# A conditioned transformer block on one core: gelu in its PSUM bank, h parts from there, xhat on ScalarE, down one group behind

**Trace summary.** One profiled execution on the slowest core, in us unless ns is written; L12 is line 12 of the kernel. 1 busy time (PEld: TensorE's weight loads), 2 busy tenths in 40 slices (PEclk: granted clock), 3 DMA queues, 4 the chain that ended last, 5 costly groups with the idle time before them and its releaser, 6 DMA issues.

```text
span 100.1 us, 1805 instructions
## 1 busy us (share of the span) xinstructions
PE 91.7 (92%) x584; PEld 78.6 (78%) x584; DVE 80.3 (80%) x182; ACT 58.9 (59%) x127; POOL 65.4 (65%) x54
## 2 busy tenths in 40 slices
PE   5989969999999969997999789999999999999960
PEld 4767834998698939885987479898998989899960
DVE  0486895999994999899489999799929891819991
ACT  5456289948689583994798006954089473564000
POOL 5065714455996799494995919458199999793800
PEclk9999999999999999999999999999999999999999
DMA  2999999085000920000000000000202000232053
GB/s 29 373 298 358 404 404 340 20 261 158 0 0 13 339 74 7 0 0 0 0 0 0 0 7 0 0 0 0 105 0 105 0 0 6 106 107 109 0 199 115
DMA packets 6792, 9.85 MB, mean 98 GB/s; under 512 B 872, under 2 KB 3704, under 8 KB 6784
## 3 DMA queue, kind: packets, MB, share of 16 engines
q1 hardware_dynamic: 6608, 9.73, 28.3%
q10 hardware_dynamic: 144, 0.01, 0.1%
q0 software_dynamic: 32, 0.02, 0.1%
HBM read 7.64 MB, written 2.11 MB: 97 GB/s over the span
## 4 chain that ended last, share of the span: by engine, by line
PE 33%; DVE 33%; POOL 16%; issue 6%; DMA 5%; SPq 3%; ACT 2%; DVEq 0%
DVE xhat L413 9%; POOL branch L584 7%; DVE norm_lo L425 6%; POOL xres L589 6%; PE ps_down L692 6%; PE ps_down L694 6%; PE ps_down L693 6%; DVE stats L382 6%; DMA xres<-in_x_dram 5%; PE ps_up L670 5%; PE ps_up L669 5%; PE ps_up L679 5%; DVE branch L444 3%; POOL rstd L578 3%; DVE mean_rstd L401 2%
## 5 line engine op out<-in xcount | busy, mean ns | idle before, releaser
L318 ACT ACTIVATE h<-ps_up,up_bias 128x256 f32<-128x256 f32 x48 | 19.7, 485 | 17.7 <-DVE h_lo L436 14.3
L584 POOL TENSOR_TENSOR branch<-branch,gate 128x512 f32<-128x512 f32 x14 | 22.7, 1619 | 10.0 <-DVE branch L444 9.9
L692 PE MATMUL ps_down<-w_down_hi,h_hi 128*128 128x256 f32 x80 | 23.0, 288 | 1.3 <-DVE h_lo L436 1.3
L436 DVE TENSOR_TENSOR h_lo<-h,h_hi 128x512 fp32r<-128x512 f32 x22 | 21.6, 1008 | 2.2 <-ACT h_hi L328 2.2
L694 PE MATMUL ps_down<-w_down_hi,h_lo 128*128 128x256 f32 x80 | 22.6, 283 | 0.0
L693 PE MATMUL ps_down<-w_down_lo,h_hi 128*128 128x256 f32 x80 | 22.6, 283 | 0.0
L589 POOL TENSOR_TENSOR xres<-xres,branch 128x512 f32<-128x512 f32 (+1 forms) x14 | 19.5, 1396 | 2.0 <-POOL branch L584 1.2
L669 PE MATMUL ps_up<-norm_hi,w_up_lo 128*128 128x512 f32 (+1 forms) x48 | 19.7, 411 | 0.2
L670 PE MATMUL ps_up<-norm_hi,w_up_hi 128*128 128x512 f32 (+1 forms) x48 | 18.9, 393 | 0.0
L328 ACT ACTIVATE h_hi<-h 128x512 fp32r<-128x512 f32 x24 | 14.3, 632 | 6.4 <-PE ps_down L694 5.8
L382 DVE BATCH_NORM_STATS2 stats<-xres 128x6 f32<-128x256 f32 x32 | 11.7, 411 | 7.8 <-POOL xres L589 4.2
(11 more groups left out here) (65 smaller groups left out, 119.4 us busy)
## 6 DMA issues: line engine op xcount, KB each, us to landing
xres<-in_x_dram SPq DMA_DIRECT2D x8, 256.0 KB, 5.5
gate<-gate_scratch SPq DMA_DIRECT2D x4, 512.0 KB, 4.5
ada_sb<-in_ada_w_dram SPq DMA_DIRECT2D x6, 256.0 KB, 5.8
out_dram<-xres SPq DMA_DIRECT2D x6, 256.0 KB, 2.1
w_up<-in_ff_w_dram SPq DMA_DIRECT2D x1, 512.0 KB, 7.1
w_down<-in_ff_w_dram SPq DMA_DIRECT2D x1, 512.0 KB, 7.6
out_dram<-xres SPq DMA_DIRECT2D x4, 128.0 KB, 1.7
w_up<-in_w_dram SPq DMA_DIRECT2D x1, 256.0 KB, 4.0
```

Of the source, the lines that this page charges most:

```text
L318: act.activation(h[:, m, cols], ps_up[m][:, cols], func, bias=up_bias[layer][:, m, bass.ds(b, 1)]).then_inc(gelu_done[m], 1)
L436: dve.tensor_tensor(h_lo[:, m:m + 2, cols], h[:, m:m + 2, cols], h_hi[:, m:m + 2, cols].bitcast(F32), ALU.subtract).then_inc(h_lo_ready[m ...
L584: pool.tensor_tensor(branch[:, hb, :, :], branch[:, hb, :, :], gate[:, bass.ds(HALVES * i + hb, 1), :].to_broadcast([P, CT, D]), ALU.mult) ...
L692: pe.matmul(dst, h_hi[:, m, rows], w_down_hi[layer][:, m, :], start=(m == 0), stop=False)
```

**Timings so far.**

| What | Value |
|---|---|
| profiled span | 100.1 us |
| time of the execution, median of the runs | 102.05 us |
| PE busy (modelled ends) | 91.7 us (92%), x584 |
| DVE busy | 80.3 us (80%), x182 |
| POOL busy | 65.4 us (65%), x54 |
| ACT busy | 58.9 us (59%), x127 |
| granted TensorE clock, whole span | 9 of 10 or more in every slice |

**Computes.**

```python
emb = jnp.dot(jax.nn.silu(t), ada_w) + ada_b
shift_msa, scale_msa, gate_msa, shift_mlp, scale_mlp, gate_mlp = jnp.split(emb, 6, axis=-1)
norm = _ln(x) * (1.0 + scale_msa[:, None]) + shift_msa[:, None]
h = jax.nn.gelu(jnp.dot(norm, ssm_w1) + ssm_b1, approximate=False)
x = x + gate_msa[:, None] * (jnp.dot(h, ssm_w2) + ssm_b2)
norm2 = _ln(x) * (1.0 + scale_mlp[:, None]) + shift_mlp[:, None]
hf = jax.nn.gelu(jnp.dot(norm2, ff_w1) + ff_b1, approximate=True)
x = x + gate_mlp[:, None] * (jnp.dot(hf, ff_w2) + ff_b2)
```

**Patch.**

`gelu` writes its result back into the PSUM bank that `up` filled; `h` in SBUF is gone, and both parts of `h` are made from the bank, one chunk of 512 tokens at a time. In the narrow layer odd groups use banks 2 and 3. The parts of `h`, xhat and branch get two slots each. The transpose banks hold one token half with both feature chunks, where they held one feature chunk with both halves. ScalarE makes xhat of all groups but group 0, from factors that GpSimd computes whole; GpSimd gets the low part of the second `w_up`, VectorE gets every low part of `h`. Group 0 goes through `up` by token halves. The narrow `down` of group i-1 runs whole, ahead of `up` of group i+1. The loads are in another order. All loops are unrolled. The diff is cut: below the declarations only added and unchanged lines are shown.

```diff
+    def bank(i, m):
+        return m + M[0] * (i % 2) if i < NG else m
+    def run(i):
+        return i // 2 if i < NG else NG // 2 + i - NG
...
-        xhat = sb("xhat", [P, TILES, D])
+        xhat = sb("xhat", [P, XSLOTS, TILES, D])
...
-        h = sb("h", [P, MMAX, GT])
-        h_hi = sb("h_hi", [P, MMAX, GT], F32R)
-        h_lo = sb("h_lo", [P, MMAX, GT], F32R)
-        branch = sb("branch", [P, HALVES, CT, D])
+        h_hi = sb("h_hi", [P, HSLOTS, MMAX, GT], F32R)
+        h_lo = sb("h_lo", [P, HSLOTS, MMAX, GT], F32R)
+        branch = sb("branch", [P, BSLOTS, HALVES, CT, D])
...
-        ps_tr = [psum(f"ps_tr{k}", [P, GT]) for k in range(KD)]
+        ps_tr = [psum(f"ps_tr{hb}", [P, KD, HT]) for hb in range(HALVES)]
...
+            def share_gates(n):
                 sp.wait_ge(gates_ready, n + 1)
                 sp.dma_start(gate_scratch[:, n, :], gate_rows[:, n, :]).then_inc(gates_stored[n], 16)
                 sp.wait_ge(gates_stored[n], 16)
+                for q in range(2):
+                    rows = slice(B // 2 * q, B // 2 * (q + 1))
+                    sp.dma_start(gate[:, B * n + rows.start:B * n + rows.stop, :],
+                                 gate_scratch[rows, n, :].rearrange("(a b) f -> a b f", a=1
                                                                     ).to_broadcast([P, B // 2, D])
+                                 ).then_inc(gates_loaded[2 * n + q], 16)
...
+            load_x(0)
+            load_x(1)
+            load_ada(0, SCALE)
+            load_ada(0, SHIFT)
+            load_w(w_up[0], w1, w_up_loaded[0])
+            load_x(2)
+            load_x(3)
+            load_w(w_down[0], w2, w_down_loaded[0])
+            load_ada(0, GATE)
+            load_ada(1, SCALE)
+            load_ada(1, SHIFT)
+            load_ada(1, GATE)
+            load_x(4)
+            load_x(5)
+            load_w(w_up[1], ff_w1, w_up_loaded[1])
+            load_down_bias(0, b2)
+            load_x(6)
+            load_x(7)
+            share_gates(0)
+            load_w(w_down[1], ff_w2, w_down_loaded[1])
+            load_down_bias(1, ff_b2)
+            share_gates(1)
...
+            def normalise(i):
+                g, slot = group_of(i), i % XSLOTS
+                act.wait_ge(offset_done, i)
+                if i >= XSLOTS:
+                    act.wait_ge(transposed, halves(i - XSLOTS, 1))
+                for t in range(TILES):
+                    act.activation(xhat[:, slot, t, :], xres[:, g, t, :], ACT.Identity,
+                                   bias=mean_rstd[:, i, t:t + 1], scale=rstd[:, i, t:t + 1]
+                                   ).then_inc(xhat_ready, 1)
+            def split_norm(i, hb):
+                act.wait_ge(transposed, halves(i, hb))
+                for k in range(KD):
+                    b = HALVES * i + hb
+                    act.activation(norm_hi[:, group_of(i), k, half(hb)], ps_tr[hb][:, k, :], ACT.Identity,
+                                   scale=scale[:, k, b:b + 1]).then_inc(norm_hi_ready, 1)
+            def gelu(i, m):
+                func, u = (ACT.Gelu, ACT.Gelu_apprx_tanh)[layer_of(i)], bank(i, m)
+                act.wait_ge(up_done[u], halves(run(i), 1))
+                for hb in range(HALVES):
+                    b = HALVES * group_of(i) + hb
+                    act.activation(ps_up[u][:, half(hb)], ps_up[u][:, half(hb)], func,
+                                   bias=up_bias[layer_of(i)][:, m, b:b + 1]).then_inc(gelu_done[u], 1)
+            def split_h(i, m):
+                u = bank(i, m)
+                if i >= HSLOTS:
+                    act.wait_ge(down_done, halves(i - HSLOTS, 1))
+                act.wait_ge(gelu_done[u], halves(run(i), 1))
+                act.activation(h_hi[:, i % HSLOTS, m, :], ps_up[u][:, :], ACT.Identity).then_inc(h_hi_ready[u], 1)
...
+            split_norm(0, 0)
+            split_norm(0, 1)
+            normalise(1)
             split_weight(w_down_hi[0], w_down[0], w_down_loaded[0], w_down_hi_ready[0])
             act.wait_ge(up_bias_ready, 1)
-            narrow_step(0, first=True)
+            gelu(0, 0)
+            gelu(0, 1)
+            split_norm(1, 0)
+            split_norm(1, 1)
+            split_h(0, 0)
+            split_h(0, 1)
+            normalise(2)
             split_weight(w_up_hi[1], w_up[1], w_up_loaded[1], w_up_hi_ready[1])
-            narrow_step(1)
-            narrow_step(2)
+            for i in range(1, NG - 1):
+                gelu(i, 0)
+                split_h(i, 0)
+                gelu(i, 1)
+                split_norm(i + 1, 0)
+                split_norm(i + 1, 1)
+                split_h(i, 1)
+                normalise(i + 2)
+                if i == 1:
+                    split_weight(w_down_hi[1], w_down[1], w_down_loaded[1], w_down_hi_ready[1])
+            gelu(NG - 1, 0)
+            split_h(NG - 1, 0)
+            gelu(NG - 1, 1)
             act.wait_ge(scale_ready, 2)
-            narrow_step(3, norm_reused=True)
+            split_norm(NG, 0)
+            split_norm(NG, 1)
+            split_h(NG - 1, 1)
+            act.activation(table_probe[:, 2:3], minus_half[:, 0:1], ACT.Gelu_apprx_tanh)
+            normalise(NG + 1)
             act.wait_ge(up_bias_ready, 2)
-            wide_step(NG)
-                wide_step(i)
-            wide_step(LAST, last=True)
+            for i in range(NG, LAST + 1):
+                gelu(i, 0)
+                split_h(i, 0)
+                gelu(i, 1)
+                if i < LAST:
+                    split_norm(i + 1, 0)
+                    split_norm(i + 1, 1)
+                split_h(i, 1)
+                if i + 2 <= LAST:
+                    normalise(i + 2)
+                gelu(i, 2)
+                split_h(i, 2)
+                gelu(i, 3)
+                split_h(i, 3)
...
+            def normalise_first(hb):
+                dve.wait_ge(rstd_done, hb + 1)
+                for t in range(CT * hb, CT * (hb + 1)):
+                    dve.tensor_scalar(xhat[:, 0, t, :], xres[:, 0, t, :],
+                                      meanvar[:, 0, t, 0:1], rstd[:, 0, t:t + 1],
                                       ALU.subtract, ALU.mult).then_inc(xhat_ready, 1)
...
+            def split_h(i, m):
+                u, slot = bank(i, m), i % HSLOTS
+                dve.wait_ge(h_hi_ready[u], run(i) + 1)
+                dve.tensor_tensor(h_lo[:, slot, m, :], ps_up[u][:, :], h_hi[:, slot, m, :].bitcast(F32),
+                                  ALU.subtract).then_inc(h_lo_ready[u], 1)
+            def add_bias(i, hb):
+                dve.wait_ge(down_done, halves(i, hb))
+                if i >= BSLOTS:
+                    dve.wait_ge(residual_done, halves(i - BSLOTS, hb))
+                dve.tensor_tensor(branch[:, i % BSLOTS, hb, :, :], ps_down[hb][:, :, :],
+                                  down_bias[layer_of(i)][:, :].rearrange("p (a f) -> p a f", a=1
+                                                                         ).to_broadcast([P, CT, D]),
                                   ALU.add).then_inc(biased, 1)
...
+            ln_sums(0, 0)
+            ln_sums(0, 1)
+            normalise_first(0)
             dve.wait_ge(biases_loaded, 16)
             scale_of(0)
+            normalise_first(1)
             shift_of(0)
+            ln_sums(1, 0)
+            split_norm(0, 0)
+            ln_sums(1, 1)
+            split_norm(0, 1)
             up_bias_of(0)
             dve.wait_ge(gate_bias_loaded, 16)
             gate_of(0)
+            ln_sums(2, 0)
+            ln_sums(2, 1)
             scale_of(1)
+            split_norm(1, 0)
+            split_norm(1, 1)
             shift_of(1)
+            split_h(0, 0)
+            split_h(0, 1)
+            ln_sums(3, 0)
+            ln_sums(3, 1)
+            split_h(1, 0)
+            dve.wait_ge(down_bias_loaded[0], 16)
+            add_bias(0, 0)
+            add_bias(0, 1)
+            split_norm(2, 0)
+            split_norm(2, 1)
+            split_h(1, 1)
+            dve.wait_ge(w_up_loaded[1], 16)
+            up_bias_of(1)
             gate_of(1)
-            narrow_step(2, norm_reused=False)
-            narrow_step(3, norm_reused=True)
-            wide_step(4, 0)
-            wide_step(5, 1)
-            wide_step(6, 1, ln=False)
-            wide_step(7, 1, ln=False, last=True)
+            split_h(2, 0)
+            ln_sums(4, 0)
+            split_norm(3, 0)
+            split_norm(3, 1)
+            add_bias(1, 0)
+            split_h(2, 1)
+            ln_sums(4, 1)
+            add_bias(1, 1)
+            split_h(3, 0)
+            ln_sums(5, 0)
+            split_norm(4, 0)
+            split_norm(4, 1)
+            add_bias(2, 0)
+            split_h(3, 1)
+            ln_sums(5, 1)
+            add_bias(2, 1)
+            dve.wait_ge(down_bias_loaded[1], 16)
+            for i in range(NG, LAST + 1):
+                split_h(i, 0)
+                if i + 2 <= LAST:
+                    ln_sums(i + 2, 0)
```

(198 more changed lines are left out.)

407 lines of the change are left out of this document (75 added, 332 removed).

**Estimate beforehand.** TensorE was taken to bound the last 38 us, and before that the loop residual, statistics, normalise, transpose, up, down to set the pace. Sum: 102.05 - 2.5 - 1.0 - 0.3 + about 0.5 = 98.7 us, range 94.8 to 102.3.

**Effect.** New time over old: 1.0917, so slower.

| | before | after |
|---|---|---|
| time, median of the runs | 102.16 us | 112.58 us (110.60 to 113.63, 4 runs) |
| ratio to before | 1 | 1.0917, 95% interval 1.0788 to 1.1046 |
| profiled span | 100.1 us | 111.2 us (the execution took 113.0 us) |
| PE / DVE / ACT / POOL busy | 91.7 / 80.3 / 58.9 / 65.4 us | 97.6 / 58.1 / 64.9 / 62.2 us |

What follows compares the result with a forecast made beforehand.

Steps and rivals of the forecast that it cites:

- the way to the other side: GpSimd's factors for group i+2 wait for later VectorE halves: 1.2 us lost in each of four steps, 103.5 us.
- new waits: Term of the sum for waits that the change adds: about 0.5 us.
- GpSimd's added work: Extra small operations and the inherited 1,024-element w_up remainder on GpSimd: about 2.4 us, but before the residual chain begins.
- The prediction's first reading: TensorE bounds the last 38 us, its matmuls running without a gap after 58.98 us, their number unchanged.
- xhat on ScalarE: At TensorE's wait for group 6's xhat: four tiles take some 1.6 instead of 3.4 us, start at once; worth 2.5 us.
- In-place gelu: On ScalarE, removes the wait before gelu on which it idles 14.3 us.
- The relief of GpSimd: xhat leaving VectorE (14 us) speeds GpSimd's branch operation (1.27 us undisturbed, 2.28 beside VectorE): perhaps 1 us over GpSimd's chain.
- The tail: At the end TensorE is nearly solid already; the earlier last h_lo gives 0.3 us at most.

**Why the prediction was wrong.**

The change was forecast to save 3.4 us and cost 10.4 (102.16 to 112.58 us). The main cause of the slowdown is the order of VectorE's queue in the new programs. The layer norm statistics of the groups of the second layer stand behind low parts of h, and the second half's also behind the norm parts of the next group. The kernel before took the statistics at the head of each step. With the statistics moved ahead in that one queue, and TensorE's clock held up by zero matmuls in its early waits, the kernel took 102.83 us, 1.3% above the kernel before (interval 0.6 to 2.0%), where the change as it stands is 9.2% above it. Moving those of group 4 alone brought the ratio from 1.092 to 1.040. With all of them moved and no zero matmuls the fastest of six executions took 102.07 us (the kernel before on the same chip: 101.80 us, median), so by this one execution the order alone brings back nearly the whole loss where the clock stays up.

**The mechanism.** The factors are the numbers per token, made by GpSimd from the statistics, with which xhat is computed. With the late statistics, each engine waits for another in a circle: factors (GpSimd), xhat, gelu and high part of h (ScalarE), low part and statistics (VectorE), factors of the next group. The factors of groups 4 to 7 came 10.7, 10.2 and 12.9 us apart, and the first of them 9.7 us later than before, at 43.95 us, though their residual was ready at 32.84 us. With the clock held up by zero matmuls and the order left alone the turns stayed at 10.7, 10.2 and 12.9 us. With the statistics ahead as well, the factors of group 4 came 3.0 us after their residual instead of 11.1 us. The circle costs most at its entry: group 4 accounts for 9.7 of the 11.7 us by which group 7 is late (some 3.4 of these 9.7 with the lost clock, by the run that held it), and the three turns behind it for 2.0 us, since before they took 8.5, 11.2 and 12.1 us. The circle passes through ScalarE's queue too, where gelu stands behind xhat; whether it could be cut there instead, with xhat placed behind gelu, was not tried. No busy time shows this: VectorE's fell from 80.3 to 58.1 us while the kernel became slower.

The Trainium skill, "TensorE: Matmul & The Clock Gate", section "Architectural detail: the array is 16× 32×32, not 1× 128×128", says that ScalarE and VectorE are strict first-in-first-out queues. The trace agrees: statistics with their data ready at 32.84 us ran at 40.96 us behind other work, and ran early once the program put them ahead.

**The step of the prediction that failed.** It named this path, statistics of the second half behind a low part of h, as the way to the other side, priced it at 1.2 us for each of four steps without a row to size it, and came to 103.5 us. Measured, it is 8.1 us for the first such group (from 32.84 to 40.96 us), more than the four steps together, and 4.6 us (32.99 to 37.60) with the clock held up. The sum itself held only about 0.5 us for new waits. It went through the old order of the chain, in which the factors only had to wait for the residual, and did not follow the new queues once around. That 0.5 us is the term that was mis-sized: it came to some 10 us, nearly all of which goes away with the order and the clock.

A second step failed with it: the gains did not arrive in the total. With the statistics ahead and the clock held the kernel was still 1.0 us above the one before (102.83 against 101.80 us), where the sum had it 3.4 us below. GpSimd's added work was put at nothing, as lying before the residual chain. But from the statistics of group 7 to its finished factors it now takes GpSimd 1.9 us (75.86 to 77.79), where VectorE and GpSimd took 1.4 us before (64.69 to 66.05), and so in each turn, and the remainder of the second w_up stood directly ahead of the first residual.

The prediction's first reading was also off in size: from 58.98 us to the end of the kernel before, at 100.1 us, it is 41 us, not 38.

**xhat on ScalarE** was to start at once, take 1.6 us for four tiles and be worth 2.5 us. The four tiles took 2.08 us, as the same work already did on ScalarE in the kernel before (from 12.88, 27.08 and 35.53 us). In the change as it stands ScalarE waited 20.5 us in all for the factors, with gelu behind that wait. With the statistics ahead and the clock held, xhat of group 6 did start at once (0.03 us after its factors) and ended 2.1 us after them, against 4.35 us after rstd before. So some 2.2 us were won at this wait, and lost ahead of it: xhat of group 4 began at 37.47 us there, 1.9 us later than before, and that of group 5 at 46.95 us, 3.3 us later. With xhat of groups 2, 5, 6 and 7 put back on VectorE, and the statistics left late, the kernel took 113.66 us (fastest 111.06), and the factors still came 10.7, 10.6 and 11.5 us apart: putting it back is no cure.

**In-place gelu** did end its wait for the low part of h (14.3 us before, none after). The wait moved: VectorE now waits 33.7 us for the high part. Ending a wait of an engine that does not bound the kernel was worth nothing here.

**The relief of GpSimd** came, but not from where the prediction had it: its gate product fell from 1,619 to 1,286 ns, 4.7 us over 14 of them, and VectorE's low part of h from 1,008 to 688 ns. The prediction put it down to xhat leaving VectorE. With xhat of the four groups back on VectorE the product took 1,308 ns and the low part 682 ns, so nearly all of it comes with the low part of h that reads the PSUM bank. It bought nothing, since GpSimd waited 27.1 us for statistics. The Trainium skill, "SBUF — State Buffer", section "Who interferes with whom", says that a two-input VectorE operation contends with GpSimd's reads when both its inputs are in SBUF. The trace agrees: the low part of h now has one input in PSUM, and both operations are shorter.

**The clock** was not in the sum. Before, the longest wait of TensorE after the first matmuls was 1.01 us by the profile, and the clock stayed at 1.00; after, TensorE ran at the lower level after waits that ended at 19.45, 31.98, 44.73 and 55.46 us. With zero matmuls in these waits the clock stayed at 1.00 in the profiled execution, and the ratio was 1.080 instead of 1.092, about one per cent. Between the two profiled executions it is 3.3 us (spans of 111.2 and 107.9 us), all of it won before the factors of group 4, since the turns behind them kept their length. With the statistics ahead, zero matmuls in the early waits bring down the median and the spread, but not the best time: without them the kernel took 105.23 us (102.07 to 107.51), with them 102.83 us (102.45 to 104.91). The Trainium skill, "TensorE: Matmul & The Clock Gate", section "HAM oscillation — how this bites in real kernels", describes such falls of the clock behind waits for a DMA. Here they come behind waits for other engines.

**The tail.** The prediction took TensorE to be nearly solid at the end and gave the earlier last low part of h 0.3 us at most. From the factors of group 7 to the end it is 34.0 us before (66.05 to 100.1) and 33.4 us after (77.79 to 111.2). These 0.6 us also hold the shorter xhat of group 7, so the low part's share is not shown. In the change as it stands the chain that ended last reaches TensorE only at 83.45 us, 27.8 us before the end.

**What stays open** is the last 1.3%. In the profiled execution with the statistics ahead and the clock held (104.17 us), GpSimd began the first gate product at 29.17 us, against 25.64 us before. It stood directly behind the remainder of the second w_up (26.85 us, 2.36 us long), which the change gave to GpSimd, though VectorE had added the bias for both halves of group 0 by 28.03 us: at least 1.1 us of the 3.5 us are the remainder's. The bias came later too, with the narrow down one group behind; in the kernel before the first half was through at 25.41 us. Neither was tried alone.

**What to carry to other kernels.**

When work is moved between engines that run in-order queues, follow one full turn of the loop through the new queues and write down for each entry what it must wait for behind its neighbours. An operation that feeds the next turn, such as statistics, goes ahead of those that only feed TensorE later. Idle time that a change frees on an engine is no gain until the chain that ended last goes through it, and when each group's factors are ready, set beside the same times of the kernel before, shows where the loss comes in: here most of it was there at the first group of the second layer.

**What the runs showed of the hardware.**

In the profile of the changed kernel the granted clock fell to 0.50 four times, each time beside a wait of TensorE: one of 1.78 us before 19.45 us (behind eight transposes and eight matmuls of 8 columns), one of 0.56 us before 31.98 us (behind 16 matmuls of 8 columns and four of 256), one of 1.68 us before 44.73 us and one of 1.91 us before 55.46 us (both behind twelve matmuls of 512 columns). The length of the wait alone does not tell: the kernel before kept 1.00 over a wait of 1.01 us before 58.06 us, and the kernel with group 4's statistics ahead kept it over a wait of 0.56 us before 35.06 us, behind the same small matmuls. Executions of one kernel differ too: with all statistics ahead the mean granted clock was 0.948 to 0.996 in five of six. In the sixth it was recorded as 1.00 where the matmuls of 256 columns came 0.25 us apart instead of 0.14 us; there the starts of neighbouring matmuls are the better witness.

The subtraction that makes the low part of h (128x512) took 1,008 ns on VectorE with both inputs in SBUF and 688 ns with one in PSUM, and GpSimd's product of the same size 1,619 and 1,286 ns beside it.
